# A transformer block on eight cores: input normalisation two tiles ahead, weights in halves, next-stage loads into dying buffers

**Profile.** How to read it: one execution, slowest core, us unless ns; L and a number is a source line. 1 busy time by engine, 2 the same in 40 slices (tenths; PEclk the granted TensorE clock), 3 DMA queues, 4 the chain that set the end, 5 groups by cost and what they waited for, 6 DMA issues and landing times.

```text
span 3299.8 us, 36627 instructions; the slowest of 8 cores (3287.1 to 3299.8 us)
## 1 busy us (share of the span) xinstructions
PE 3124.6 (95%) x14311; PEld 1334.6 (40%) x14592; DVE 556.2 (17%) x878; ACT 920.8 (28%) x1379; POOL 154.5 (5%) x256
## 2 busy tenths in 40 slices
PE   4769999999999986999999999999999999999999
PEld 2334333333333332444444444444444444444444
DVE  4431344444444351000000000000000000000001
ACT  2323877777777750000000000000000000000000
POOL 1120000000000000000000000000000000000000
PEclk9989999999999998999999999999999999999999
DMA  5233333333333346644444444467544444444442
GB/s 129 71 84 61 58 58 69 76 62 90 58 58 90 58 99 157 128 76 76 76 76 75 77 77 77 77 154 163 117 77 77 77 77 77 76 76 76 76 87 86
DMA packets 78296, 279.33 MB, mean 85 GB/s; under 512 B 8368, under 2 KB 24880, under 8 KB 57648
## 3 DMA queue, kind: packets, MB, share of 16 engines
q0 software_dynamic: 34208, 192.95, 34.0%
q1 hardware_dynamic: 43920, 84.01, 7.9%
HBM read 436.31 MB, written 33.55 MB: 142 GB/s over the span
## 4 chain that ended last, share of the span: by engine, by line
PE 91%; DMA 4%; DVE 2%; issue 2%; ACT 1%; POOL 0%; SPq 0%; DVEq 0%; ACTq 0%; POOLq 0%
PE PS L618 60%; PE PS L166 19%; PE PS L520 6%; PE PS L496 5%; DMA h_d<-HO 1%; DMA Wv<-Wv 1%; DMA acc_d<-AC 1%; DMA Wq<-Wq 1%; DVE xnb L286 0%; PE PS L297 0%; DVE st L272 0%; DVE st L273 0%; DVE CB L533 0%; DMA AC<-xT 0%; ACT TH L391 0%
## 5 line engine op out<-in xcount | busy, mean ns | idle before, releaser
L618 PE MATMUL PS<-HBa,WB 128*128 128x512 bf16 x4515 | 990.2, 379 | 7.8 <-ACT HBa L630 2.7
L618 PE MATMUL PS<-HBb,WB 128*128 128x512 bf16 x4516 | 990.2, 379 | 7.6 <-ACT HBb L630 2.7
L508 ACT ACTIVATE eT<-PS,p 128x512 bf16<-128x512 f32 x972 | 620.0, 685 | 206.5 <-PE PS L496 206.2
L618 PEld LDWEIGHTS PS<-HBa,WB 128*128 128x128 bf16 x4608 | 450.9, 98 | 547.5 <-issue 4.7
L618 PEld LDWEIGHTS PS<-HBb,WB 128*128 128x128 bf16 x4608 | 450.7, 98 | 546.9 <-issue 3.6
L166 PE MATMUL PS<-XN,W 128*128 128x512 bf16 x1985 | 595.8, 385 | 37.7 <-DVE HO L401 31.5
L643 DVE SCALAR_TENSOR_TENSOR UO<-PS,cv,UO 128x512 f32<-128x512 f32 x32 | 24.0, 751 | 1934.1 <-PE PS L618 1822.6
L630 ACT ACTIVATE HBa<-PS,cv 128x1024 bf16<-128x1024 f32 x64 | 71.2, 1113 | 926.4 <-PE PS L618 926.4
L520 PE MATMUL PS<-eT,V 128*128 128x512 bf16 x956 | 293.5, 379 | 11.3 <-DVE CB L533 9.6
L630 ACT ACTIVATE HBb<-PS,cv 128x1024 bf16<-128x1024 f32 x64 | 71.2, 1113 | 800.4 <-PE PS L618 800.4
L166 PEld LDWEIGHTS PS<-XN,W 128*128 128x128 bf16 x2048 | 162.1, 98 | 270.6 <-issue 147.5
(11 more groups left out here) (49 smaller groups left out, 723.5 us busy)
## 6 DMA issues: line engine op xcount, KB each, us to landing
WB<-h1sl POOLq DMA_DIRECT2D x64, 1024.0 KB, 8.2
WB<-h2sl POOLq DMA_DIRECT2D x64, 1024.0 KB, 8.0
W<-w POOLq DMA_DIRECT2D x64, 512.0 KB, 5.4
xin<-xk SPq DMA_DIRECT2D x32, 512.0 KB, 3.9
h_d<-HO SPq DMA_DIRECT2D x128, 128.0 KB, 3.5
WB<-w3sl POOLq DMA_DIRECT2D x16, 1024.0 KB, 8.1
AC<-xT SPq DMA_DIRECT2D x32, 256.0 KB, 3.4
acc_d<-AC SPq DMA_DIRECT2D x32, 256.0 KB, 3.6
```

Source lines behind the costliest of these rows:

```text
L508: t = bank_free[bank] = ACT.do(lambda e, bank=bank, slot=slot, h=h: e.activation(eT[slot][:, :], BK[bank], AF.Exp, bias=p2[:, h * 32 + kt: ...
L618: f = lambda e, o=o, W=W, c=c, n=n, src=src: e.matmul(o, W[:, c, :], src[:, c, n * 512:(n + 1) * 512], start=(c == 0), stop=(c == 31))
```

**Old kernel.**

| what | value |
|---|---|
| median of 3 executions | 3298.08 us (3297.12 to 3298.35) |
| profiled execution: time, span of its slowest core | 3301.3 us, 3299.8 us |
| spans of the 8 cores; granted TensorE clock | 3287.1 to 3299.8 us; 0.987 to 0.990 |
| TensorE matmul busy | 3124.6 us (95%) |
| VectorE, ScalarE, GpSimd busy | 556.2, 920.8, 154.5 us |
| chain that ended last | PE 91%, DMA 4%, DVE 2%, issue 2%, ACT 1% |

**Reference program.**

```python
# inputs x: (4, 4096, 1024) float32; 16 heads of 64
xn = _layernorm(x)                                   # mean 0, variance 1 over the last axis, eps 1e-5
q, k, v = split_heads(xn @ Wq + bq), split_heads(xn @ Wk + bk), split_heads(xn @ Wv + bv)
scores = einsum('bhqd,bhkd->bhqk', q, k) / 8 + alibi_slope[h] * (key_pos - query_pos)   # no mask
attn = softmax(scores) @ v  ->  merge heads  ->  @ Wo + bo
h = silu(xn @ w1.T * w1_s) * (xn @ w2.T * w2_s)      # hidden 4096, ternary weights
h = gelu(h @ h1.T * h1_s)                            # 4096 x 4096
h = gelu(h @ h2.T * h2_s)                            # 4096 x 4096
out = x + attn + h @ w3.T * w3_s
```

**Change tried.** It does four things. (1) Wk and Wv are loaded in column halves, the half of head pairs 4 to 7 first, and four further input loads wait for these halves; seven input buffers (four of them over V) serve the first 14 tiles, three the rest. (2) Statistics run three tiles and the normalisation two tiles ahead of the transposes; V and K work of up to two tiles stays in the queue of pieces while the next transposes are issued; the eviction of V moves from VectorE to ScalarE; filling V's ones and making the tables p2 and ws moves later. (3) XN is laid out so that its other-rows upper half is contiguous, and Wq is loaded there once V of tile 15 is done; Wo, which lies at the same place, is loaded after Q. (4) Q is laid out by query chunk; in the last chunk of attention four of the eight pieces of h are loaded after head pairs 5 and 4, and slabs WB0 to WB4 before attention ends; the other four pieces of h are loaded with 17 matmul pieces queued between them. RESERVE, the number of ffn1 pieces kept for after attention, goes from 130 to 80.

```diff
-RESERVE = 130
+RESERVE = 80
-    XN = sb("XN", [128, 2, 8, 2048], BF16, XN_AT)
+    XN = sb("XN", [128, 2, 2, 8, 1024], BF16, XN_AT)
-    Q = sb("Q", [128, 8, 2048], BF16, Q_AT)
+    Q = sb("Q", [128, 4, 8, 512], BF16, Q_AT)
-    xin = [sb(f"xin{i}", [128, 1024], F32, DYN_AT + 4096 * i) for i in range(3)]
-    xnb = [sb(f"xnb{i}", [128, 1024], BF16, DYN_AT + 12288 + 2048 * i) for i in range(2)]
+    xin = [sb(f"xin{i}", [128, 1024], F32, DYN_AT + 4096 * i if i < 3 else V_AT + 2304 + 4096 * (i - 3))
+           for i in range(7)]
+    xnb = [sb(f"xnb{i}", [128, 1024], BF16, DYN_AT + 12288 + 2048 * i if i < 2 else V_AT) for i in range(3)]
-    Wq = sb("Wq", [128, 8, 1024], BF16, DYN_AT)
+    Wq = sb("Wq", [128, 8, 1024], BF16, 49152)
...
-    for i in range(4):
-        for W, nm, lw in ((Wk, "Wk", l_wk), (Wv, "Wv", l_wv)):
-            POOL.dma(lw[i], W[:, 2 * i:2 * i + 2, :],
-                     WD[nm][256 * i:256 * (i + 1), :].rearrange("(d p) j -> p d j", p=128))
+    slot_of = [i % 7 if i < 14 else (i - 14) % 3 for i in range(NKT)]
...
+    def load_w(hf):
+        cols = slice(512 * hf, 512 * hf + 512)
+        for W, nm, lw in ((Wv, "Wv", l_wv), (Wk, "Wk", l_wk)):
+            t_w[nm, hf] = POOL.dma(lw[hf], W[:, :, cols], WD[nm][:, cols].rearrange("(d p) j -> p d j", p=128))
+
+    load_w(1)
+    for nm, i in (("Wv", 3), ("Wv", 4), ("Wk", 5), ("Wk", 6)):
+        SP.wait(t_w[nm, 1])
+        t_x[i] = load_x(i)
...
-        DVE.wait(tok)
-        bank_free[bank] = DVE.do(lambda e: e.tensor_copy(dst, src))
+        ACT.wait(tok)
+        bank_free[bank] = ACT.do(lambda e: e.copy(dst, src))
...
+            if c == 7:
+                yield from kv_units(c, [kt], 1)
+                if kt == 28:
+                    PE.wait(t_n)
+                    yield from k_units(c, 1)
+                    yield from kv_units(c, [31, 30, 29, 28], 0)
+                    yield from k_units(c, 0)
+            else:
+                yield from kv_units(c, [kt], 1)
+                yield from kv_units(c, [kt], 0)
+                if kt % 4 == 0:
+                    PE.wait(t_n)
+                    yield from k_units(c, 1)
+                    yield from k_units(c, 0)
+        fill.append(work())
...
+    for i in range(3):
+        ln_stats(i)
+    for i in range(2):
+        ln_apply(i)
     for i in range(NKT):
-        t_next = ln_stats(i + 1) if i + 1 < NKT else None
-        ln_apply(i, t_sd)
-        t_sd = t_next
+        if i + 3 < NKT:
+            ln_stats(i + 3)
+        if i + 2 < NKT:
+            ln_apply(i + 2)
...
         ln_transpose(i)
-        if PE_after:
...
-        pump(19)
-    POOL.wait(t_apply[NKT - 1], t_tr[NKT - 1])
-    t_wq = POOL.dma(l_wq, Wq[:, :, :], WD["Wq"].rearrange("(d p) j -> p d j", p=128))
+        if i == 1:
+            tables()
+        if i == 2:
+            POOL.wait(t_w["Wv", 1])
+            load_w(0)
+        while len(fill) > 2:
+            pump(1)
+        if t_half is None and 15 in t_vdone:
+            t_half = (PE.sem, PE.n)
+            POOL.wait(t_half)
+            t_wq = POOL.dma(l_wq, Wq[:, :, :], WD["Wq"].rearrange("(d p) j -> p d j", p=128))
...
+        if qc == 2:
+            for s in range(2, 5):
+                load_wb(s, (PE.sem, PE.n))
...
+            if qc == 3 and P == 5:
+                load_h(0, [0, 1], (PE.sem, PE.n))
+                for s in range(2):
+                    load_wb(s, (PE.sem, PE.n))
+            if qc == 3 and P == 4:
+                load_h(0, [2, 7], (PE.sem, PE.n))
...
     last_wo = wo(3)
-    load_h(0, t_attn)
-    for s in range(2):
-        load_wb(s, t_attn)
+    for c in (3, 4, 5, 6):
+        load_h(0, [c], t_attn)
+        pump(17)
     drain()
     fill.append(last_wo)
     drain()
     t_a = (PE.sem, PE.n)
-    for s in range(2, 6):
-        load_wb(s, t_a)
+    load_wb(5, t_a)
```

More of the change, by code:

```diff
@@ L118, in build_nc @@
     idb = sb("idb", [128, 128], BF16, TAB_AT + 3104)
-    st = sb("st", [128, 2, 32], F32, TAB_AT + 3360)
+    st = sb("st", [128, 4, 16], F32, TAB_AT + 3360)
     eps = sb("eps", [128, 1], F32, TAB_AT + 3616)
-    xin = [sb(f"xin{i}", [128, 1024], F32, DYN_AT + 4096 * i) for i in range(3)]
-    xnb = [sb(f"xnb{i}", [128, 1024], BF16, DYN_AT + 12288 + 2048 * i) for i in range(2)]
+    xin = [sb(f"xin{i}", [128, 1024], F32, DYN_AT + 4096 * i if i < 3 else V_AT + 2304 + 4096 * (i - 3))
+           for i in range(7)]
+    xnb = [sb(f"xnb{i}", [128, 1024], BF16, DYN_AT + 12288 + 2048 * i if i < 2 else V_AT) for i in range(3)]
     idf = sb("idf", [128, 128], F32, DYN_AT + 24576)
     XV = [sb(f"XV{i}", [128, 8, 128], BF16, DYN_AT + 16384 + 2048 * i) for i in range(4)]
-    Wq = sb("Wq", [128, 8, 1024], BF16, DYN_AT)
+    Wq = sb("Wq", [128, 8, 1024], BF16, 49152)
     eT = [sb(f"eT{i}", [128, 512], BF16, DYN_AT + 1024 * i) for i in range(6)]
@@ L149, in lanes @@
         return [Lane(sem(f"{n}{i}")) for i in range(k)]
-    l_x, l_c, l_wk, l_wv, l_wq, l_wo = (lanes("l_x", 3), lanes("l_c", 1)[0], lanes("l_wk", 4),
-                                        lanes("l_wv", 4), lanes("l_wq", 1)[0], lanes("l_wo", 1)[0])
+    l_x, l_c, l_wk, l_wv, l_wq, l_wo = (lanes("l_x", 7), lanes("l_c", 1)[0], lanes("l_wk", 2),
+                                        lanes("l_wv", 2), lanes("l_wq", 1)[0], lanes("l_wo", 1)[0])
     l_w12, l_ho, l_xt, l_ac = lanes("l_w12", 3), lanes("l_ho", 3), lanes("l_xt", 2), lanes("l_ac", 2)
@@ L173, in build_nc, with load_x @@
     t_cv = SP.dma(l_c, cv[:, :], cvec)
-    for i in range(3):
-        SP.dma(l_x[i], xin[i][:, :], xk[31 - i])
-    for i in range(4):
-        for W, nm, lw in ((Wk, "Wk", l_wk), (Wv, "Wv", l_wv)):
-            POOL.dma(lw[i], W[:, 2 * i:2 * i + 2, :],
-                     WD[nm][256 * i:256 * (i + 1), :].rearrange("(d p) j -> p d j", p=128))
+    slot_of = [i % 7 if i < 14 else (i - 14) % 3 for i in range(NKT)]
+    slot_next = [next((j for j in range(i + 1, NKT) if slot_of[j] == slot_of[i]), None) for i in range(NKT)]
+    def load_x(i):
+        return SP.dma(l_x[slot_of[i]], xin[slot_of[i]][:, :], xk[31 - i])
+    t_x = {i: load_x(i) for i in range(3)}
     DVE.raw(lambda e: e.memset(eps[:, :], EPS))
@@ L186, in build_nc @@
     t_idb = POOL.do(lambda e: e.tensor_copy(idb[:, :], idf[:, :]))
+    t_w = {}
+    def load_w(hf):
[6 more added lines that the diff above has]
+        t_x[i] = load_x(i)
     one2 = float(np.frombuffer(np.uint32(0x3F803F80).tobytes(), np.float32)[0])
     ones = V.bitcast(F32).rearrange("p (t c) -> p t c", c=96)[:, :, 32:64]
[L189 to L197, removed]
+    ACT.wait(t_cv)
     kv_bank = deque([3, 4, 5, 6, 7])
@@ L206, in k_unit @@
         kv_bank.rotate(-1)
-        PE.wait(*[l.tok() for l in l_wk])
+        PE.wait(t_w["Wk", P // 4])
+        c0 = (t0 % 16) * 64
         tok = yield from mms(bank, n * 128, [(Wk[:, d, P * 128:(P + 1) * 128],
-                                              XN[:, :, d, t0 * 64:t1 * 64]) for d in range(8)], 2)
+                                              XN[:, :, c // 4, d, c0:c0 + n * 64]) for d in range(8)], 2)
         ko = KOFF[P] + (t0 - PK0[P]) * 128
@@ L220, in v_unit @@
         m = pb - pa
-        PE.wait(*[l.tok() for l in l_wv])
-        PE.wait(t_xv[kt])
+        PE.wait(t_w["Wv", pa // 4], t_xv[kt])
         tok = yield from mms(bank, m * 128, [(XV[kt % 4][:, d, :], Wv[:, d, pa * 128:pb * 128])
                                              for d in range(8)])
-        if pb == NP:
+        if pa == P0[kt]:
             t_vdone[kt] = tok
@@ L229, in v_unit, with kv_units, k_units @@
         src = BK[bank][:, 0:m * 128].rearrange("p (m s r) -> p m s r", s=2, r=64)
-        DVE.wait(tok)
-        bank_free[bank] = DVE.do(lambda e: e.tensor_copy(dst, src))
+        ACT.wait(tok)
+        bank_free[bank] = ACT.do(lambda e: e.copy(dst, src))
         yield
[L234 to L239, removed]
+    def kv_units(c, kts, hf):
+        for kt in kts:
+            pa = max(P0[kt], 4 * hf)
+            if pa < 4 * hf + 4:
+                yield from v_unit(kt, pa, 4 * hf + 4)
+    def k_units(c, hf):
+        for P in range(4 * hf + 3, 4 * hf - 1, -1):
             if PK0[P] < 4 * c + 4:
@@ L263, in build_nc @@
     t_ev = [None, None]
-    t_xv, t_vdone = {}, {}
+    t_xv, t_vdone, t_sd = {}, {}, {}
     def ln_stats(i):
[L267 to L271, removed]
+        s = st[:, i % 4, :]
+        x = xin[slot_of[i]]
+        DVE.wait(t_x[i])
+        if i >= 4:
+            DVE.wait(t_apply[i - 4])
         DVE.do(lambda e: e.bn_stats(s[:, 0:6], x[:, 0:512]))
@@ L276, in ln_stats, with ln_apply @@
         ACT.wait(t)
[L277 to L281, removed]
+        t_sd[i] = ACT.do(lambda e: e.activation(s[:, 14:15], s[:, 13:14], AF.Sqrt, bias=eps[:, 0:1], scale=1.0))
+    def ln_apply(i):
+        s = st[:, i % 4, :]
+        DVE.wait(t_sd[i])
         t = DVE.do(lambda e: e.reciprocal(s[:, 15:16], s[:, 14:15]))
         DVE.wait(t)
-        if i >= 2:
-            DVE.wait(t_tr[i - 2])
```

(91 more changed lines are left out.)

**Estimate beforehand.** TensorE was taken as full except in three stretches: up to Q, Wq's load and the end of attention. Gains of 15 + 33 + 7 + 27 = 82 us gave 3216 us, range 3186 to 3252.

**Effect.** The kernel now needs 2.9% less time.

The changed kernel took 3200.48 us (median of 4, 3199.36 to 3201.17) against 3297.84 us for the kernel before in the same comparison: the ratio is 0.9706, 95% interval 0.9693 to 0.972. The time fell by 97 us.

The account below looks back on a forecast made before the run.

Parts of the forecast that it names:

- the main mechanism: Before Q: the vector queue held normalisation behind V evictions waiting for TensorE; scalar-engine eviction and normalising two tiles ahead breaks that, 33 us.
- 15 us for starting on half the weights: Kernel start: only half of Wv needed first, V starting near 22 us; 15 us gained.
- The second halves: Kernel start: the second halves of the weights arrive only near 45 us, limiting the start's gain to 15 us.
- 33 of the 70.2 us of waits for normalised tiles: Before Q: 33 us of TensorE's xnb waits credited; from tile 14 three input slots remain and Wq's load competes.
- 7 us for Wq: Before the first Q matmul: TensorE's 7.7 us wait for Wq's load goes, counted as 7 us.
- the matmul work does not change: Outside the three stretches: TensorE is full and its matmul work stays the same; no gain counted.
- 27 us at the end of attention: End of attention: early half of h and two weight slabs, the rest spaced, remove about 27 us of the 38.61 us store.
- The moved pieces: Attention: the 50 pieces moved into it cost there what they save later.
- The last Wo pass: End of attention: it keeps its xT round trip, 5.36 us in one step.
- The way to be slower: First loads and attention: inefficient half-width rows, h loads stalling stores; near 3310 us, chance 0.03 of over 0.2% slower.

**Why the prediction was right, and which term it lacked.**

The forecast was 3216 us, 82 us less; measured were 97 us less, inside the range of 3186 to 3252. The direction and the main mechanism held. The gain up to the first Q matmul was too small by 13 us (68.2 against 55), nearly all of it a term that the prediction did not have.

**The main cause.** The largest part of the gain is the end of a loop between VectorE and TensorE in the first stage. VectorE's instructions stand in program order; a V eviction stood ahead of the next tile's normalisation, waited for the V matmuls, and TensorE could not transpose the next tile before that normalisation. VectorE stood 106.2 us in front of evictions, and TensorE 70.2 us in front of tiles. Moving the eviction to ScalarE in the kernel before, two lines, took it from 3295 to 3246 us, 50 us by the ratio and half of the whole gain. Putting both the eviction and the order of normalisation back into the changed kernel took it from 3200 to 3288.5 us, 89 us by the ratios. That is more than the loop cost before, since the first stage without the two cures came out 16.6 us longer than the old one (Q at 265.6 against 249.0 us). Putting back only one of them cost about 7 us each, hardly clear of the noise. So the loop can be cut at either link, and the two cures do not add up.

The prediction named this mechanism but not that either link is enough; it counted the two as one. That was the safe way to do it: adding a price for each would have counted one wait twice. The seven input slots, the early load of Wq and the 50 moved pieces were not put back one by one.

**15 us for starting on half the weights.** TensorE's idle time in the first 75 us fell from 46.7 to 35.0 us, 11.7; with all weights awaited the kernel lost about 13 us. The term was a little large: V was to start near 22 us and started at 29.4, against 42.0 before. The second halves were to arrive near 45 us; the load of the second half of Wv was issued at 38.69 us, took 17.24 us on the chain and kept TensorE waiting 4.8 us.

**33 of the 70.2 us of waits for normalised tiles, and 7 us for Wq.** Between 75 us and Q TensorE's idle time fell from 49.7 to 6.0 us, 43.7 against the 40 of these two terms. The number is close, but the reason given for it is not what happened, so this is in part luck. The prediction took only 33 because three input slots would bind from tile 14 on while Wq's load competes with the inputs. VectorE did wait for inputs, 36.1 us in all and 18.9 us of it between 75 us and Q, and one input load stands on the chain for 10.04 us while Wq loads. But with tiles normalised two ahead this hardly reached TensorE: from 75 us to Q its wait for a normalised tile fell from 35.5 us to nothing, and 5.7 us of waits for the copy XV are all that the view shows there. The other 34.7 of the 70.2 us lay in the first 75 us, where TensorE still waits for the first inputs and weights. So about half of the wait could be won, as forecast, for another reason.

**The term that was missing.** The prediction said that the matmul work does not change, and so gave busy time no term. The work is the same, yet TensorE's busy time up to Q fell from 152.6 to 139.8 us, 12.8 us. Most of that is the clock, by the estimate that follows: the granted clock of the stretch from 75 us to Q rose from 0.91 to 0.97 of 2.4 GHz as the stops went away. In that stretch TensorE was busy for 26.2 us at a granted clock of 0.50, which is 1.2 GHz, before, and for 6.2 us after; half of the difference, 10 us, is an estimate of what the clock gave back. The rest of the 12.8 was not resolved. The 0.50 of the kernel before in its stop at 1240 to 1261 us was in the rows that the prediction used, but only as a sign of idle time. The Trainium skill, "TensorE: Matmul & The Clock Gate", section "What's actually happening", calls the throttled clock the default that activity releases. The 0.50 in that stop agrees with it; the 1.00 that the profile gives for the first 42 us, with TensorE busy 4.05 us, does not. The transposes there took 1.01 us for eight, against 0.61 us at 50 us, which fits a low clock better than the 1.00. Together 11.7, 43.7 and 12.8 make the 68.2 us up to Q, against 55 forecast.

**27 us at the end of attention.** 41.7 us less there and 11.4 us more in attention leave 30.3 us. The moved pieces cost in attention what was forecast: 50 pieces, each one matmul, at 0.43 us for two are 10.8 us. The wait of the kernel before was an h store of 38.61 us, and the prediction laid it to the eight loads of h on the same queue. That is a part: with the eight loads together again, in the changed kernel, the store's step was 19.09 us, TensorE waited 9.8 to 14.0 us over the eight cores (28.7 to 32.1 before, 4.4 after), and the kernel lost 16 us. The rest of the old wait was gone even so. In the kernel before, slabs and w1/w2 slices cast by GpSimd's queue had held 38.8% of the DMA engines' time at that moment, and the change loads these slabs before attention ends and leaves fewer pieces, and so fewer slices, for after it. That the casting loads made this rest was not shown by a run. The last Wo pass kept its round trip, as forecast: 4.35 us of one xT load is on the chain.

**The way to be slower** was that half-width rows would make the first loads inefficient and that h loads inside attention would stall it. Neither came. In the first 60 us the casting loads moved 4.06 MB in 48.7% of the DMA engines' time, against 4.19 MB in 45.9% before, and the first half of Wv took 14.95 us on the chain; attention grew by 11.4 us for 10.8 us of added pieces.

**What to carry to other kernels.**

An engine that is busy for 17% of the span, as VectorE was here, can set the pace: look at what stands in front of the needed work in its own queue. Where an eviction that waits for TensorE lies ahead of the work that TensorE needs next, the two engines take turns; move the eviction to another queue or put the next work ahead of it, and price only one of the two cures. When stops of TensorE go away, add a term for its clock, worked out from its busy time at either clock in the same trace: here some 10 of 97 us.

**What the runs showed of the hardware.**

With evictions and normalisation both put back, the granted clock from 75 us to Q was 0.78, while the kernel before had 0.91 over its like stretch, though TensorE was busy for nearly the same share (130.63 of 190.60 us and 124.31 of 174.00 us, 69% and 71%). So two stretches of nearly the same busy share ran at different clocks; why was not tested.

The eight loads of h, 1 MB each, landed after a median of 33.6 us in the kernel before, beside casting loads that moved only 3.15 MB into the core, and after 14.4 us in the changed kernel with the eight loads issued together, without casting loads beside them. In 10 us of the latter stretch (1170 to 1180 us) the DMA engines moved 426 GB/s, at a busy share of 1.01; in the kernel before they moved 210 GB/s from 1222 to 1240 us, at a busy share of 1.00.
